# First stage, whole-array products: the last state sums, the gate and the finished result one step later in the next chunk

## The chip, the cores and the metric

The kernel runs on one core of a Trainium2 chip. The metric is the device time of one execution in microseconds, on that one core. Five engines with in-order instruction queues work side by side: TensorE (PE, matrix products; its weight loads are PEld), VectorE (DVE), ScalarE (ACT), GpSimd (POOL) and SyncE (SP), which here only issues DMAs. They meet at semaphores only: an instruction that waits holds back everything behind it on its own engine.

## The reference, cut to what matters

Four layers follow one another on an input of 8 images, 128 channels, 64 x 64 pixels. The change lies in the first, and there in the part that is a selective state-space layer over the 4096 pixels of each image:

```
xz = tn @ in_w + in_b;  xs, z = split(xz)
xc = silu(conv1d(xs))                                   # 128 channels
dbc = xc @ xproj_w                                      # dt, B (16), C (16)
dt = softplus(dbc[..., :R] @ dt_w + dt_b)
dA = exp(dt[..., None] * A)                             # 16 states per channel
dBx = dt[..., None] * Bm[:, :, None, :] * xc[..., None]
def step(h, inp):                                       # along the pixels
    h = dA_t * h + dBx_t
    return h, einsum('bdn,bn->bd', h, C_t)
y = ys + xc * D_ssm
y = y * silu(z)
out = y @ out_w + out_b
x_id_out = t + out
```

Besides it a 3 x 3 convolution (`hw`) of the other 64 channels is computed in the same pass, both go through a ReLU, and a residual is added. The layers behind it (a row and column propagation, a grouped convolution and a deformable convolution) are not touched.

## The kernel before, in words

The first stage (`layer0`) walks over 64 chunks of 512 pixels (`CH`), 8 per image, with the 128 channels on the partitions. A chunk has 16 steps (`NS`), one for each of the 16 states n. For each state:

- PE spreads row n of B over all partitions into a PSUM ring of four, `m_pB` (`spread_B`, L841). At step n it does so for state n + 3.
- DVE multiplies it by dt * x (`product`, L963, into `m_pB`), and runs the recurrence over the 512 pixels (L973, a scan).
- ACT makes the decay, exp(dt * A_n) (`decay`, L896), also three states ahead.
- POOL multiplies the state by C (`weigh`, L935), into a ring of eight (`NHC`).
- PE adds the weighed state into the PSUM bank `m_pY` with an identity matrix (`sum_state`, L830).

Once per chunk, `m_pY` first gets the direct term xc * D from ACT (`direct_term`, L884; it may only be written when the chunk before has been read out of the bank). The first sum of the chunk waits for it (`s.dterm`). When all 16 sums are in, DVE multiplies the bank by the gate silu(z) (`gated`, L955), PE projects it onto the output (`project_out`, L835), ACT adds the bias and takes the ReLU (`result` on ACT, L889), POOL adds the residual (`result` on POOL, L940), SP stores it, and ACT takes sums for a later normalisation (`statistics`, L902 and L905).

The next chunk's own inputs are prepared inside the same 16 steps ("parts ahead"): PE has eight products for it (the three taps of the one-dimensional convolution L570, the gate input L576, B and C L579, dt L583, the centring L559, the variance L563), and six of the 3 x 3 convolution (`taps`, L847 to L852). ACT's parts are, among others, `silu` (L641 and L644: xc from the three taps, then the gate from the gate input, with a table load for Silu before and one back for Exp and Ln behind, L645), `dt argument` (L649 to L653), `round B, C` (L657, L660) and `log` (L664 to L667). POOL's are `rest of B, C` (L680, released by L660), `softplus` (L685, L688), `dt` (L692), `dt * x` (L697) and `normalise` (L676).

What order all this has on an engine is written by hand: a table for each engine (`PE_AT`, `ACT_AT`, `POOL_AT`, `CONV_AT`, `SUM_AT`, `LATE_SUM_AT`) says at which step a part stands, and the `chunk` function of each engine puts the rest in place with tests such as `if n == 3`. Within a step PE has, in this order: the spread of B, a late sum of the chunk before, the projection, the chunk's own sums, a convolution product, the parts ahead. ACT has in a step: the decay, then the direct term, the result, the statistics, then the parts ahead. `silu` stands at step 3 of ACT.

A wait is `after(engine, semaphore, k, lag)`, which waits until the event number k - lag has happened.

Of the kernel before, what the change touches and what calls it, by code (L numbers as in the profile page):

```python
# [39 lines left out]
def after(eng, sem, k, lag=0):  # L40


    eng.wait_ge(sem, k + (1 + CREDIT - lag))


def apart(eng, passed):

    eng.sem_inc(passed, 1)
# [408 lines left out]
def layer0(nc, G, x_dram, x1_dram, c_dram):  # L457
# [8 lines left out]
    with ExitStack() as ctx:  # L466
# [52 lines left out]
        def sem(name):  # L519
# [27 lines left out]
        POOL_AT = {7: ["rest of B, C"], 9: ["softplus"], 10: ["dt"], 11: ["dt * x"], 13: ["normalise"]}  # L547
        TWO_AHEAD = ("norm", "halo", "centre", "variance", "deviation", "normalise")
        CONV_AT = {9: 1, 11: 1, 12: 1, 13: 1, 14: 1, 15: 1}
        SUM_AT = {4: (0, 1), 6: (2, 3), 7: (4, 5), 8: (6,), 9: (7,), 10: (8,), 11: (9,), 12: (10,), 13: (11,), 14: (12,),  # L550
                  15: (13,)}
        LATE_SUM_AT = {0: 14, 1: 15}

        def front_pe(g, b, c, what):
            pe, par = nc.tensor, c % 2
# [172 lines left out]
        with nc.Block() as block:  # L728
# [95 lines left out]
            @block.tensor  # L824
            def _(pe):
                def sum_state(g, n):
                    after(pe, s.HC, NS * g + n)
                    if n == 0:
                        after(pe, s.dterm, g)
                    pe.matmul(pY[:], G.ident, hc[:, n % NHC, :], start=False, stop=(n == NS - 1),  # L830
                              skip_group_check=True).then_inc(s.sum, 1)

                def project_out(g, c):
                    after(pe, s.y, g)
                    pe.matmul(pO[:], T.out[:], sz[:, c % 4, :], start=False, stop=True).then_inc(s.out, 1)  # L835

                def spread_B(g, n, par):
                    if n == 0:
                        after(pe, s.blo, g)
                    after(pe, s.S, NS * g + n, NB)  # L840
                    pe.matmul(pB[:, n % NB, :], T.pick[:, n:n + 1].to_broadcast([P, P]), bcs[:, par, :],  # L841
                              start=True, stop=True).then_inc(s.B, 1)

                def taps(g, c):
                    out = pO[:].rearrange("p (h w) -> p h w", w=W)
                    after(pe, s.fin, g, 1)
                    yield pe.matmul(pO[:], T.direct[:], xnc[:, c % 4, :], start=True, stop=False)  # L847
                    after(pe, s.xn, g)
                    for k in range(3):
                        yield pe.matmul(out, T.pairs[:, k, :], xn[:, c % 2, 0:ROWS, k:k + W], start=False, stop=False)  # L850
                    for k in range(2):
                        yield pe.matmul(out, T.low[:, k, :], xn[:, c % 2, 2:2 + ROWS, 2 * k:2 * k + W], start=False, stop=False)  # L852

                def chunk(g, b, c, prev, parts_ahead):
                    tap = taps(g, c)
                    for n in range(NS):
                        if n + 3 < NS:
                            spread_B(g, n + 3, c % 2)
                        else:
                            spread_B(g + 1, n + 3 - NS, 1 - c % 2)  # L860
                        if prev and n in LATE_SUM_AT:
                            sum_state(g - 1, LATE_SUM_AT[n])
                        if prev and n == 3:
                            project_out(g - 1, c - 1)
                        for k in SUM_AT.get(n, ()):
                            sum_state(g, k)
                        for _ in range(CONV_AT.get(n, 0)):
                            next(tap)
                        parts_ahead(n)

                def finish(g, b, c):
                    for k in LATE_SUM_AT.values():
                        sum_state(g, k)
                    project_out(g, c)
                pe.matmul(pY[:], G.ident, G.small[:, 0:CH], start=True, stop=True).then_inc(s.border, 1)
                program(pe, PE_AT, chunk, front_pe, finish, lambda: [spread_B(0, n, 0) for n in range(3)])

            @block.scalar
            def _(act):
                after(act, s.border, 0)  # L880

                def direct_term(g, c):
                    after(act, s.y, g, 1)
                    act.activation(pY[:], xc[:, c % 2, :], ACT.Copy, scale=T.D[:, 0:1]).then_inc(s.dterm, 1)  # L884

                def result(g, b, c):
                    after(act, s.out, g)
                    after(act, s.squares, 2 * g, 1)
                    act.activation(fin[:], pO[:], ACT.Relu, bias=T.fin_b[:, 0:1]).then_inc(s.fin, 1)  # L889

                def decay(g, n, par):
                    m = NS * g + n
                    if n == 0:
                        after(act, s.dt, g)
                    after(act, s.S, m, NDA)
                    act.activation(dA[:, n % NDA, :], dt[:, par, :], ACT.Exp, scale=T.A[:, n:n + 1]).then_inc(s.dA, 1)  # L896

                def statistics(g, b, c):
                    after(act, s.add, g)
                    apart(act, s.passed)  # L900
                    x = res[:, c % 2, :]
                    act.activation(fin[:], x, ACT.Copy, accum_out=G.sums[:, bass.ds(b, 1), 0, c:c + 1].rearrange("p o c -> p (o c)")).then_inc(s.squares, 1)  # L902
                    after(act, s.squares, 2 * g)
                    apart(act, s.passed)
                    act.activation(fin[:], x, ACT.Square,  # L905
                                   accum_out=G.sums[:, bass.ds(b, 1), 1, c:c + 1].rearrange("p o c -> p (o c)")).then_inc(s.squares, 1)

                def chunk(g, b, c, prev, parts_ahead):
                    for n in range(NS):
                        if n < NS - LEAD:  # L910
                            decay(g, n + LEAD, c % 2)
                        else:
                            decay(g + 1, n + LEAD - NS, 1 - c % 2)
                        if n == 3:
                            direct_term(g, c)
                        if prev and n == 4:
                            result(*prev)
                        if prev and n == 13:
                            statistics(*prev)
                        parts_ahead(n)  # L920

                def finish(g, b, c):
                    result(g, b, c)
                    statistics(g, b, c)
                program(act, ACT_AT, chunk, front_act, finish, lambda: [decay(0, n, 0) for n in range(LEAD)])

            @block.gpsimd
            def _(pool):
                def weigh(g, n):
                    m = NS * g + n  # L930
                    after(pool, s.S, m)
                    if n % 4 == 0:
                        pool.wait_ge(s.C[n // 4], 16 * g + 16)
                    after(pool, s.sum, m, NHC)
                    pool.tensor_tensor(hc[:, n % NHC, :], h[:, n, :], Cb[:, n, :], ALU.mult).then_inc(s.HC, 1)  # L935

                def result(g, b, c):
                    pool.wait_ge(s.res[c % 2], 8 * g + (16 - 8 * (c % 2)))
                    after(pool, s.fin, g)
                    pool.tensor_tensor(res[:, c % 2, :], res[:, c % 2, :], fin[:], ALU.add).then_inc(s.add, 1)  # L940

                def chunk(g, b, c, prev, parts_ahead):
                    for n in range(NS):
                        weigh(g, n)
                        if prev and n == 6:
                            result(*prev)
                        parts_ahead(n)
                program(pool, POOL_AT, chunk, front_pool, result)

            @block.vector  # L950
            def _(dve):
# [5 lines left out]
                def chunk(g, b, c, prev, parts_ahead):  # L957
# [7 lines left out]
                    for n in range(NS):  # L965
                        m = NS * g + n
                        if n + 1 < NS:
                            product(n + 1)
                        after(dve, s.U, m)
                        after(dve, s.dA, m)  # L970
                        if n % 4 == 0:
                            after(dve, s.HC, m + 3, NS)
                        dve.tensor_tensor_scan(h[:, n, :], dA[:, n % NDA, :], pB[:, n % NB, :],  # L973
                                               T.zero[:, 0:1] if c == 0 else h[:, n, CH - 1:CH],
                                               ALU.mult, ALU.add).then_inc(s.S, 1)
                        if prev and n == 2:
                            gated(*prev[0::2])

                def finish(g, b, c):
# [822 lines left out]
```

## Time and profile before

| what | value |
|---|---|
| median of 3 runs | 6994.85 us (6993.02 to 6999.82) |
| the profiled execution | 6999.36 us, its span 6997.3 us |
| first stage | from the first scan at 105.9 us to about 2130 us |
| PE, share of the span | 87% busy |
| DVE, ACT, POOL | 76%, 50%, 59% busy |

The span holds three stages with different limits, so shares of the whole span say little about the first. The page's 40 slices show it: from the second to the twelfth slice PE stands at 9 tenths and more, DVE at 9, ACT at 7 to 8, POOL at 8 to 9; then POOL falls to nothing, when the propagation stage begins. The chain of work that ended last covers only the last per cent of the span and does not reach the first stage. So what the change touches is read from views of a stretch between 700 and 1400 us, in the middle of the stage, and from the order in time of a single chunk.

### The profile page before, as it was taken

The page shows a single profiled execution, that of the slowest core. Times are in us where ns is not written, and L with a number is a line of the kernel's source. Part 1 is how long each engine was busy: PE and PEld are TensorE (multiplying, and loading weights), DVE is VectorE, ACT ScalarE, POOL GpSimd, SP SyncE. Part 2 cuts the span into 40 slices and gives each one's busy share as a digit, 9 for nine tenths or more (in the row PEclk, how much of TensorE's full clock was granted, in tenths as well). Part 3 has the DMA queues.
Part 4 walks back from the last instruction along what each step waited for, and adds up shares of the span by engine and source line. Part 5 has one row for each costly group of instructions (what it writes and reads, how often), then busy time and mean ns, then how long its engine had stood idle before and what let it go on. Part 6 is the DMA issues. An engine that isn't in the chain of part 4 may idle for free. (4 is left out here: it accounts for less than half of the span.)

```text
span 6997.3 us, 95468 instructions
## 1 busy us (share of the span) xinstructions
PE 6068.4 (87%) x20859; PEld 3295.5 (47%) x20859; DVE 5351.2 (76%) x12727; ACT 3497.7 (50%) x6735; POOL 4112.6 (59%) x3869
## 2 busy tenths in 40 slices
PE   5999999999997999999998988888888878787653
PEld 2444444444445888888886332323232323232221
DVE  6999999999994555566665478787878787787767
ACT  4878887878883111122221355454545455555444
POOL 4999998989892000010000177777777777777774
PEclk9999999999998999999999999998998989898755
DMA  5455444444442000000001478787878787878778
GB/s 193 169 181 178 169 166 169 169 166 172 163 172 99 0 3 0 0 0 0 0 0 57 129 235 251 229 258 221 266 220 268 205 274 212 270 218 257 221 210 292
DMA packets 426207, 1131.00 MB, mean 162 GB/s; under 512 B 62372, under 2 KB 194802, under 8 KB 385394
## 3 DMA queue, kind: packets, MB, share of 16 engines
q0 software_dynamic: 187200, 629.56, 30.2%
q1 hardware_dynamic: 238520, 496.79, 20.7%
q14 instruction: 406, 3.33, 0.2%
q8 instruction: 81, 1.33, 0.1%
HBM read 997.65 MB, written 128.46 MB: 161 GB/s over the span
## 5 line engine op out<-in xcount | busy, mean ns | idle before, releaser
L1236 POOL DMA_INDIRECT d_ring<-corner_table,d_idx_now x2304 | 2214.7, 961 | 871.7 <-issue 722.4
L1283 ACT ACTIVATE d_mix<-d_ring,d_w_now 128x128 f32<-128x128 f32 x2304 | 888.1, 398 | 1261.6 <-DMA d_ring<-corner_table,d_idx_now 1173.1
L935 POOL TENSOR_TENSOR X<-X 128x512 f32<-128x512 f32 x1024 | 1289.6, 1277 | 181.3 <-DVE X L973 177.7
L243 PE MATMUL prop_ps<-prop_parts,prop_w_hi 128*128 128x496 f32 (+2 forms) x4536 | 1145.4, 397 | 0.0
L1430 PE MATMUL d_ps_s<-small,d_mix 128*128 128x128 f32 x2304 | 592.9, 337 | 625.0 <-DVE d_mix L1608 617.3
L973 DVE TENSOR_TENSOR_SCAN X<-X,m_pB 128x512 f32<-128x512 f32 x896 | 1132.2, 1269 | 0.0
L1608 DVE SCALAR_TENSOR_TENSOR d_acc<-d_ring,d_w_now,d_mix 128x128 f32<-128x128 f32 x2304 | 759.9, 356 | 412.2 <-ACT d_mix L1283 404.8
L830 PE MATMUL m_pY<-X,small 128*128 128x512 f32 x2048 | 1030.7, 600 | 30.6 <-POOL X L935 27.6
L209 ACT ACTIVATE prop_parts<-X 128x256 fp32r (+1 forms) x512 | 276.6, 541 | 1337.3 <-DVE X L269 1336.8
L1430 PEld LDWEIGHTS d_ps_s<-small,d_mix 128*128 128x128 f32 x2304 | 317.8, 149 | 1258.3 <-DVE d_mix L1608 855.4
L243 PEld LDWEIGHTS prop_ps<-prop_parts,prop_w_hi 128*128 128x128 f32 x4536 | 820.3, 189 | 162.7
L841 PE MATMUL m_pB<-m_bcs,m_pick 128*128 128x512 f32 x1027 | 816.5, 796 | 0.0
L963 DVE TENSOR_TENSOR m_pB<-m_dtx,m_pB 128x512 f32<-128x512 f32 x1024 | 693.9, 678 | 125.3 <-PE m_pB L841 106.1
L896 ACT ACTIVATE X<-m_dtv,m_A 128x512 f32<-128x512 f32 x1027 | 688.6, 713 | 102.8 <-POOL m_dtv L692 81.4
L1369 PE MATMUL d_ps_out<-d_samp,d_dcn_w 128*128 128x512 f32 x1152 | 728.9, 720 | 0.0
L1608 DVE SCALAR_TENSOR_TENSOR d_acc<-d_ring,d_w_now,d_acc 128x128 f32<-128x128 f32 x2304 | 698.5, 348 | 7.5 <-issue 7.5
L1608 DVE SCALAR_TENSOR_TENSOR d_mix<-d_ring,d_w_now,d_acc 128x128 f32<-128x128 f32 x2304 | 688.8, 340 | 0.0
L238 PE MATMUL prop_ps<-prop_parts,prop_w_lo 128*128 128x248 f32 (+2 forms) x4536 | 629.2, 283 | 26.5 <-ACT prop_parts L209 26.5
L238 PEld LDWEIGHTS prop_ps<-prop_parts,prop_w_lo 128*128 128x128 f32 x4536 | 617.5, 189 | 71.8 <-ACT prop_parts L209 29.4
L1420 PE MATMUL l_ps_a<-d_xn,d_off_w 128*27 128x512 f32 x1152 | 605.9, 650 | 5.4 <-ACT d_om L1341 5.4
L830 PEld LDWEIGHTS m_pY<-X,small 128*128 128x128 f32 x2048 | 373.6, 189 | 414.0 <-issue 215.3
L252 DVE TENSOR_TENSOR prop_parts<-X,prop_parts 128x256 fp32r<-128x256 f32 x512 | 267.3, 522 | 366.6 <-ACT prop_parts L209 366.4
(231 smaller groups left out, 7139.3 us busy)
## 6 DMA issues: line engine op xcount, KB each, us to landing
X<-c_scratch SPq DMA_DIRECT2D x256, 1024.0 KB, 5.1
corner_table<-d_tT SPq DMA_DIRECT2D x512, 128.0 KB
d_ring<-corner_table,d_idx_now POOLq DMA_INDIRECT x2304
X<-in_x SPq DMA_DIRECT2D x8, 2048.0 KB, 15.5
m_res<-in_x SPq DMA_DIRECT2D x64, 256.0 KB, 4.6
x_scratch<-m_res SPq DMA_DIRECT2D x64, 256.0 KB, 2.0
X<-x_scratch SPq DMA_DIRECT2D x8, 2048.0 KB, 9.5
x_scratch<-X SPq DMA_DIRECT2D x8, 2048.0 KB, 9.2
```

The source lines that it names most:

```text
L238: pe.matmul(ps[s][:, 1, :, a:b], w_lo[:, d % 2, k * P:(k + 1) * P], hi[s][:, :, PAD + a + k - MID:PAD + b + k - MID], start=(k == MID), st ...
L243: mm = pe.matmul(ps[s][:, :, :, a:b], w_hi[:, d % 2, k * P:(k + 1) * P], parts[s][:, :, :, PAD + a + k - MID:PAD + b + k - MID], start=Fal ...
L830: pe.matmul(pY[:], G.ident, hc[:, n % NHC, :], start=False, stop=(n == NS - 1), skip_group_check=True).then_inc(s.sum, 1)
L841: pe.matmul(pB[:, n % NB, :], T.pick[:, n:n + 1].to_broadcast([P, P]), bcs[:, par, :], start=True, stop=True).then_inc(s.B, 1)
L935: pool.tensor_tensor(hc[:, n % NHC, :], h[:, n, :], Cb[:, n, :], ALU.mult).then_inc(s.HC, 1)
L963: dve.tensor_tensor(pB[:, n % NB, :], dtx[:, c % 2, :], pB[:, n % NB, :], ALU.mult).then_inc(s.U, 1)
L973: dve.tensor_tensor_scan(h[:, n, :], dA[:, n % NDA, :], pB[:, n % NB, :], T.zero[:, 0:1] if c == 0 else h[:, n, CH - 1:CH], ALU.mult, ALU. ...
L1236: pool.indirect_dma_start(out=ring[:, m % RING, :], out_offset=None, in_=flat, in_offset=bass.IndirectOffsetOnAxis(ap=idx_now[:, c % 2, m: ...
L1283: act.activation(R[:, k % 3, t, :], ring[:, m % RING, 0:P], ACT.Copy, scale=w_now[:, c % 2, 4 * m:4 * m + 1]).then_inc(s_r0, 1)
L1369: pe.matmul(ps_out[:], dcn_w[:, k, :], samp[:, k % 3, :], start=(k == 0), stop=(k == TAPS - 1)).then_inc(s_dcn, 1)
L1430: pe.transpose(ps_s[k % 3][:, t, :], R[:, k % 3, t, :], G.ident).then_inc(s_turn, 1)
L1608: dve.scalar_tensor_tensor(R[:, k % 3, t + j, :] if corner == 3 else acc[:, t + j, :], ring[:, m % RING, corner * P:(corner + 1) * P], w_n ...
```

## The change

Everything that finishes a chunk moves one step (of 16) further into the next chunk, and the residual addition on POOL two steps:

- PE: sums 0 and 1 at step 5 instead of 4; sums 11 and 12 at steps 14 and 15 instead of 13 and 14, none at step 13; sums 13, 14 and 15 at steps 0, 1, 2 of the next chunk (before: sum 13 at step 15, then 14 and 15 at steps 0 and 1). The projection at step 4 instead of 3.
- DVE: the gate behind scan 3 instead of scan 2.
- ACT: the direct term at step 4 instead of 3, the result at 5 instead of 4.
- POOL: the residual addition behind weighed state 8 instead of 6.

```
-        SUM_AT = {4: (0, 1), 6: (2, 3), 7: (4, 5), 8: (6,), 9: (7,), 10: (8,), 11: (9,), 12: (10,), 13: (11,), 14: (12,),
-                  15: (13,)}
-        LATE_SUM_AT = {0: 14, 1: 15}
+        SUM_AT = {5: (0, 1), 6: (2, 3), 7: (4, 5), 8: (6,), 9: (7,), 10: (8,), 11: (9,), 12: (10,), 14: (11,), 15: (12,)}
+        LATE_SUM_AT = {0: 13, 1: 14, 2: 15}
...
-                        if prev and n == 3:
+                        if prev and n == 4:
                             project_out(g - 1, c - 1)
...
-                        if n == 3:
+                        if n == 4:
                             direct_term(g, c)
-                        if prev and n == 4:
+                        if prev and n == 5:
                             result(*prev)
...
-                        if prev and n == 6:
+                        if prev and n == 8:
                             result(*prev)
...
-                        if prev and n == 2:
+                        if prev and n == 3:
                             gated(*prev[0::2])
```

On ACT, around the direct term of one chunk (names: `m_pY` is the bank of sums, `m_xc` and `m_sz` the two outputs of `silu`, `X<-m_dtv,m_A` the decays). Before:

```order
L604 ACTIVATE m_un<-m_un 128x2 [waits m_cv,m_u]
L896 ACTIVATE X<-m_dtv,m_A 128x512 [waits m_S] x2
L884 ACTIVATE m_pY<-m_xc,m_D 128x512 [waits m_y]
L641 ACT_TABLE_LOAD [waits m_dtx,m_dterm]
L641 ACTIVATE m_xc<-m_pf,m_scan_b 128x512 [waits m_cv]
L644 ACTIVATE m_sz<-m_pf,m_in_b 128x512 [waits m_out,m_z]
L645 ACT_TABLE_LOAD
L896 ACTIVATE X<-m_dtv,m_A 128x512 [waits m_S]
L889 ACTIVATE m_fin<-m_pO,m_finb 128x512 [waits m_squares_summed,m_out]
```

and now:

```order
L604 ACTIVATE m_un<-m_un 128x2 [waits m_cv,m_u]
L896 ACTIVATE X<-m_dtv,m_A 128x512 [waits m_S] x2
L641 ACT_TABLE_LOAD [waits m_dtx,m_dterm]
L641 ACTIVATE m_xc<-m_pf,m_scan_b 128x512 [waits m_cv]
L644 ACTIVATE m_sz<-m_pf,m_in_b 128x512 [waits m_out,m_z]
L645 ACT_TABLE_LOAD
L896 ACTIVATE X<-m_dtv,m_A 128x512 [waits m_S]
L884 ACTIVATE m_pY<-m_xc,m_D 128x512 [waits m_y]
L896 ACTIVATE X<-m_dtv,m_A 128x512 [waits m_S]
L889 ACTIVATE m_fin<-m_pO,m_finb 128x512 [waits m_squares_summed,m_out]
```

The direct term has gone behind the two Silu activations, the table load after them and one decay; `m_cv` is given by the third tap on PE, `m_z` by the gate input.

On PE, from the end of the gate input of the next chunk to the product for dt (`m_pB` is the spread of B, `m_pO` the projection, `m_pY` the sums). Before:

```order
L576 MATMUL m_pf<-m_un,m_inz 128x512 [waits m_u,m_lnv]
L841 MATMUL m_pB<-m_bcs,m_pick 128x512 [waits m_S]
L835 MATMUL m_pO<-m_sz,m_out 128x512 [waits m_y]
L841 MATMUL m_pB<-m_bcs,m_pick 128x512 [waits m_S]
L830 MATMUL m_pY<-X,small 128x512 [waits m_dterm,m_HC]
L830 MATMUL m_pY<-X,small 128x512 [waits m_HC]
L841 MATMUL m_pB<-m_bcs,m_pick 128x512 [waits m_S]
L579 MATMUL m_pf<-m_xc,m_bc 128x512 [waits m_xc]
L583 MATMUL m_pf<-m_xc,m_dt 128x512 [waits m_xc,m_sz]
```

and now:

```order
L576 MATMUL m_pf<-m_un,m_inz 128x512 [waits m_u,m_lnv]
L841 MATMUL m_pB<-m_bcs,m_pick 128x512 [waits m_S] x2
L835 MATMUL m_pO<-m_sz,m_out 128x512 [waits m_y]
L841 MATMUL m_pB<-m_bcs,m_pick 128x512 [waits m_S]
L830 MATMUL m_pY<-X,small 128x512 [waits m_dterm,m_HC]
L830 MATMUL m_pY<-X,small 128x512 [waits m_HC]
L579 MATMUL m_pf<-m_xc,m_bc 128x512 [waits m_xc]
L583 MATMUL m_pf<-m_xc,m_dt 128x512 [waits m_xc,m_sz]
```

Between the gate input and the first sum there is one spread of B more than before, and the two sums now stand directly ahead of the products for B, C and dt.

## Rows read from the trace of the kernel before

**Rows 1.** Busy time by stretch: start:end, length, then PE, PEld, DVE, ACT, POOL, clock, DMA.
```profile
700.00:1050.00 350.00, 343.29 (x863) 160.61 (x863) 325.07 (x365) 281.62 (x466) 316.47 (x255) 1.00 0.49 168
```
**Rows 2.** Waits, 700 to 1400 us: engine, line <- releaser: total us, times, longest.
```profile
ACT m_pY L884 <- DVE m_sz L955: 77.5, 22, 3.9
...
PEld m_pY L830 <- POOL X L935: 60.3, 112, 0.9
```
**Rows 3.** Groups of instructions, 1020 to 2112 us, ACT: the direct term.
```profile
L884 ACT ACTIVATE m_pY<-m_xc,m_D 128x512 f32<-128x512 f32 x35 | 24.2, 692 | 125.1 <-DVE m_sz L955 125.1
```
**Rows 4.** Timeline of PE: start, us, engine, line, operation, count [idle before].
```profile
1056.78 1.02 PE L830 MATMUL m_pY<-X,small 128*128 128x512 f32 x2
...
1059.59 1.02 PE L576 MATMUL m_pf<-m_un,m_inz 128*128 128x512 f32 x2
...
1061.76 1.88 PE L830 MATMUL m_pY<-X,small 128*128 128x512 f32 x4
...
1064.57 1.02 PE L583 MATMUL m_pf<-m_xc,m_dt 128*128 128x512 f32 x2
1065.02 0.80 PE L841 MATMUL m_pB<-m_bcs,m_pick 128*128 128x512 f32 x1
...
1066.97 0.80 PE L841 MATMUL m_pB<-m_bcs,m_pick 128*128 128x512 f32 x1
...
1078.97 0.79 PE L841 MATMUL m_pB<-m_bcs,m_pick 128*128 128x512 f32 x1
1080.02 1.12 PE L830 MATMUL m_pY<-X,small 128*128 128x512 f32 x2 [0.25 <-POOL X L935]
...
1081.43 0.80 PE L841 MATMUL m_pB<-m_bcs,m_pick 128*128 128x512 f32 x1
```
**Rows 5.** Timeline of ACT, the same chunk, and the direct term 33 chunks later.
```profile
1058.56 0.69 ACT L884 ACTIVATE m_pY<-m_xc,m_D 128x512 f32<-128x512 f32 x1 [3.87 <-DVE m_sz L955]
...
1061.15 0.68 ACT L644 ACTIVATE m_sz<-m_pf,m_in_b 128x512 f32<-128x512 f32 x1
1061.85 1.28 ACT L645 ACT_TABLE_LOAD   x1
1063.15 0.72 ACT L896 ACTIVATE X<-m_dtv,m_A 128x512 f32<-128x512 f32 x1
1063.78 0.67 ACT L889 ACTIVATE m_fin<-m_pO,m_finb 128x512 f32<-128x512 f32 x1
...
1065.62 0.69 ACT L649 ACTIVATE m_ea<-m_pf,m_dtb 128x512 f32<-128x512 f32 x1
...
1067.78 0.59 ACT L660 ACTIVATE m_bcf<-m_pf 80x512 f32<-80x512 f32 x1
...
2104.11 0.69 ACT L884 ACTIVATE m_pY<-m_xc,m_D 128x512 f32<-128x512 f32 x1 [3.86 <-DVE m_sz L955]
```
**Rows 6.** Timeline of DVE, the same chunk: the gate and the scan behind it.
```profile
1057.84 0.69 DVE L955 TENSOR_TENSOR m_sz<-m_pY,m_sz 128x512 f32<-128x512 f32 x1 [0.93 <-PE m_pY L830]
...
1059.04 1.27 DVE L973 TENSOR_TENSOR_SCAN X<-X,m_pB 128x512 f32<-128x512 f32 x1
```
**Rows 7.** Timeline of POOL: the end of one chunk, then the next one's middle.
```profile
1053.19 6.19 POOL L935 TENSOR_TENSOR X<-X 128x512 f32<-128x512 f32 x5
...
1069.67 1.26 POOL L680 TENSOR_TENSOR m_bcs<-m_bcf,m_bcs 32x512 fp32r<-32x512 f32 x1
...
1076.22 1.27 POOL L935 TENSOR_TENSOR X<-X 128x512 f32<-128x512 f32 x1
...
1078.68 1.28 POOL L935 TENSOR_TENSOR X<-X 128x512 f32<-128x512 f32 x1
```
**Rows 8.** Timeline of SP's DMA queue, the chunk before that one.
```profile
1036.86 0.35 SPq L759 DMA_DIRECT2D x_scratch<-m_res  x1
...
1039.32 16.73 SPq L769 DMA_DIRECT2D X<-c_scratch  x4
```
**Rows 9.** The page's DMA issues: the loads of C, KB each, us to landing.
```profile
X<-c_scratch SPq DMA_DIRECT2D x256, 1024.0 KB, 5.1
```

## The prediction

> **What bounds the kernel now.** I read the stretches first: in the middle of the first stage PE is busy for 343.29 of 350 us at full granted clock, more than any other engine [rows 1]. Then the period of a chunk: the direct term on ACT comes once per chunk; 35 of them lie in the stretch of [rows 3], so 33 chunks lie between 1058.56 and 2104.11 [rows 5], and a chunk takes 1045.55 / 33 = 31.68 us.
>
> How much of that is PE's own work? Two sums, a spread, the product for B and C, then dt: from the start of sum 0 to the start of dt are 2.81 us, three f32 products and one spread. A whole step with two f32 products and one spread takes 1066.97 - 1065.02 = 1.95 us [rows 4]. So an f32 product takes 0.86 us and a spread 0.23. A chunk has 31 f32 products (16 sums, 8 parts ahead, 6 of the convolution, 1 projection) and 16 spreads: 26.66 + 3.68 = 30.34 us. The other 1.34 us are stalls. The waits name them: PE's weight loads for the sums wait for POOL's weighed states, ACT's direct term for the gate [rows 2]. Only the first costs time. In the timeline the step from 1078.97 to 1081.43 takes 2.46 us instead of 1.95, because sum 11 waits for weighed state 11 [rows 4]; the step behind it (sum 12) is as long. That is 1.02 of the 1.34. ACT's 3.87 us in front of the direct term [rows 5] are spare time: the sum that needs it starts 3.20 us after it began.
>
> **What the change removes.** Sums 11 and 12 come a step later, so their stalls should go: -1.02. Shifting work between steps does not change the 30.34.
>
> **What it adds on ACT and PE.** Here lies the price. Before, the direct term was ahead of `silu` in ACT's queue; now it stands behind both Silu activations, a table load and a decay. The second Silu waits for the gate input on PE. So sum 0 now hangs on the gate input. Counted from the start of the gate input:
> - It is ready for ACT 1.05 later (as dt at 1064.57 releases ACT at 1065.62 [rows 4, 5]).
> - From that Silu to the load are 0.70, from the load to the decay 1.30, from the decay to the next instruction 0.63; that one is now the direct term. It takes 0.69 [rows 5]. Then 0.06 until PE starts (weighed state 11 ends at 1079.96 [rows 7], its sum starts at 1080.02 [rows 4]). Sum: 4.43 us.
> - PE needs from the gate input to sum 0 1061.76 - 1059.59 = 2.17 now, plus one more spread, 0.23: 2.40.
>
> PE thus stalls 2.03 us per chunk. A product that has waited also holds the next one back: from the late sum 11 to the next spread are 1.41 us [rows 4], against 0.86 + 0.45 = 1.31, so 0.10 more. The gate on DVE is no rival release: it comes 1.06 after the start of sum 15 and lasts 0.69 [rows 4, 6], and sum 15 now starts two products, 1.72 us, before the gate input, so it is over about when the gate input begins. Nor is the spread just ahead of sum 0: it needs the scan behind the gate, which ends 2.47 us after the gate starts [rows 6], some two microseconds before sum 0 can go.
>
> Behind the waiting sum on PE are sum 1, the products for B, C and dt, and all later spreads, which DVE waits for. `dt argument`, rounding and POOL's preparation therefore slip with it.
>
> **What it adds on POOL.** The residual addition moves from behind state 6, where POOL waits for scans anyway, to behind state 8, in the crowded part. Does that make a sum late? From the start of dt on PE: 1.05 to ACT; 1065.62 to 1067.78 and 0.59 more to the rounded C, 2.75 [rows 5]; a hand-over of 0.06; from `rest of B, C` to weighed state 10 now 6.55, and 1.23 for the addition (two operations take 1078.68 - 1076.22 = 2.46); the state itself 1.27; 0.06 to PE [rows 7]. Sum: 12.97. PE gets from dt to sum 10 in 0.45 + 6 x 1.95 + 0.64 = 12.79 (0.64 is what a step leaves ahead of its sum: 1.95 - 0.86 - 0.45). So sum 10, whose step is unchanged, waits 0.18, and 0.10 follow. Sum 11 then comes 0.96 + 2 x 0.86 + 2 x 0.23 = 3.14 behind it, state 11 only 2.46 behind state 10; sum 12 another 1.95, state 12 another 2.46: 5.09 against 4.92, so it is in time by 0.17.
>
> **SP.** The store behind the addition stands ahead of the store and the loads of the next C, so these go late too. From the start of the gate on DVE: gate input 0.66, sum 0 5.1, dt 7.8, `rest of B, C` 11.6; then it, state 8 and the addition, 1.3 each: the addition ends at 15.5. The loads go out 2.46 after the store [rows 8], at some 18. Landing takes 5.1 [rows 9], two at once at most 10.2: until 28.2. They are wanted when POOL reaches state 0: state 10 starts at 11.6 + 7.8 = 19.4, the row of five states that begins with state 14 starts 8.65 later (1053.19 + 31.68 - 1076.22), and state 0 is its third, 2.5 in [rows 7]: 30.6. Hidden; without that cover a load would cost its own delay, up to 5 us a chunk.
>
> **Sum.** 30.34 + 2.03 + 0.10 + 0.18 + 0.10 = 32.75 us per chunk, 1.07 more than now; 64 chunks give 68.5 us. The profiled execution took 6999.36, so 7067.9 by its clock; it lay 4.5 above the median, so about 7063. The unknown: whether the two waits add or overlap (lower end: the stall at sum 0 alone, 32.47, +50 us; upper end: the 0.32 us of today's small stalls, 1.34 - 1.02, stay as well, 33.07, +89 us). I take the sum, as most of it is one queue's length in measured rows.
>
> One rule speaks for a dearer path. The row shows the load 0.70 us after the Silu started, 0.02 after it ended, and the decay 0.02 after the load's end [rows 5]: 1.30 in all. The Trainium skill (ScalarE: Activation LUTs, What ACT_TABLE_LOAD costs) states 1283 ns for a load and some 1380 ns of drain at each switch of sets. With that drain on the path the sum would be 64 x 1.38 = 88 us higher; the trace agrees on the load and shows no drain here, so I leave it out.
>
> **Rivals.**
> 1. Faster. The direct term is in time after all, since ACT has idle time to spare [rows 2], and only the POOL stalls go: 30.34 + 0.28 = 30.62, -1.06 x 64 = -68, 6927 us. Against it: ACT's queue is in order, and its spare time lies ahead of the Silu, not behind it. It decides if ACT's path takes less than the 2.40 us of PE.
> 2. No change: the wait at sum 0 is about 1 us, half of the sum above, and takes exactly the place of the stalls removed; about 6995. It would need the path from the gate input to the direct term shorter by a table load, which the rows do not offer.
> 3. Much slower by POOL: the addition makes states 10, 11 and 12 all late by half a microsecond, as 11 and 12 are today, on top of the wait at sum 0: 1.02 more per chunk, 65 us on 7063, 7128. For it: sum 12 has only 0.2 us of room. Against: each late sum gives the next one time.
> 4. Much slower by the table load: a switch right behind a wait costs a second load's time, 1.28 us, 82 us more, 7145. Against: the load follows its Silu, and the decay the load, within 0.02 us [rows 5]. It is the case that the Trainium skill's rule above would bring.
>
> **How the numbers follow.** The forecast, sum 0 waiting some 2 us, has 0.80, with its own range of 7045 to 7084; faster 0.07; no change 0.05; the two dearer ones 0.05 and 0.03. A measurement of this kernel tells 0.2%, 14 us, from no change. The forecast's whole range and both dearer rivals are slower than that: 0.88; the same 0.05; faster 0.07. The range for 8 in 10 is a little wider than the forecast's own, 7035 to 7098.
>
> **What would show it.** Right: PE's waits have a line for the sums released by ACT's direct term, some 2 us in each chunk; the wait of ACT's direct term for the gate is gone, and ACT waits instead in front of a Silu for PE; the steps of sums 11 and 12 are back at 1.95, sum 10 has a short wait; the direct term comes every 32.7 us; the later stages are unchanged. Wrong: no wait on the direct term in PE's list (rival 1); sums 11 and 12 still waiting for POOL (rival 3); a gap around the second table load (rival 4); a wait of POOL for a load of C (SP's cover gone).

## The result, and the profile after

The changed kernel takes 7164.91 us (median of 8 runs, 7159.96 to 7175.1) against 6994.52 for the kernel before beside it: a ratio of 1.0244 with a 95% interval of 1.0233 to 1.0255. So it is slower, as predicted, but by 170 us instead of 68. The profiled execution took 7153.49 us (span 7151.4), 154.1 more than that of before. All of it arises in the first stage: POOL's last residual addition there starts at 2296.08 us instead of 2136.81, 159 later, and the stages behind it take 5 us less.

First the busy times of the same stretch (columns as in [rows 1]):

```profile
700.00:1050.00 350.00, 328.80 (x801) 153.31 (x800) 306.23 (x339) 262.55 (x430) 293.43 (x237) 0.97 0.43 153
```

PE, busy for 343.29 us before [rows 1], has lost 14.5 us of these 350, and its granted clock reads 0.97 instead of 1.00: two losses, not one. The waits between 700 and 1400 us (columns as in [rows 2]) name the first:

```profile
POOL m_bcs L680 <- ACT m_bcf L660: 72.2, 21, 4.2
...
ACT m_xc L641 <- PE m_pf L570: 43.9, 16, 2.8
PE m_pY L830 <- ACT m_pY L884: 37.5, 20, 2.0
PEld m_pY L830 <- POOL X L935: 34.2, 100, 0.7
```

PE now waits for the direct term, 20 times for 1.9 us. The weight loads' wait for POOL has shrunk from 60.3 to 34.2 us [rows 2]. ACT no longer waits for the gate (77.5 us there); it waits in front of a Silu for the third tap. ACT's timeline in one chunk (columns as in [rows 4]) has the new path in one piece:

```profile
1064.14 0.69 ACT L641 ACTIVATE m_xc<-m_pf,m_scan_b 128x512 f32<-128x512 f32 x1 [2.76 <-PE m_pf L570]
1065.00 0.69 ACT L644 ACTIVATE m_sz<-m_pf,m_in_b 128x512 f32<-128x512 f32 x1 [0.17 <-PE m_pf L576]
1065.70 1.28 ACT L645 ACT_TABLE_LOAD   x1
1067.00 0.72 ACT L896 ACTIVATE X<-m_dtv,m_A 128x512 f32<-128x512 f32 x1
1067.62 0.67 ACT L884 ACTIVATE m_pY<-m_xc,m_D 128x512 f32<-128x512 f32 x1
```

Silu waits for the gate input; load, decay and direct term follow without a gap; the direct term ends at 1068.3. PE's timeline of that chunk, of its sums 10 to 12, and of the chunk behind it, from the gate input on:

```profile
1063.94 1.02 PE L576 MATMUL m_pf<-m_un,m_inz 128*128 128x512 f32 x2
...
1068.44 3.56 PE L830 MATMUL m_pY<-X,small 128*128 128x512 f32 x4 [1.93 <-ACT m_pY L884]
1071.79 1.16 PE L579 MATMUL m_pf<-m_xc,m_bc 128*128 128x512 f32 x2
1072.79 1.02 PE L583 MATMUL m_pf<-m_xc,m_dt 128*128 128x512 f32 x2
...
1084.94 0.80 PE L841 MATMUL m_pB<-m_bcs,m_pick 128*128 128x512 f32 x1
1085.81 1.13 PE L830 MATMUL m_pY<-X,small 128*128 128x512 f32 x2
...
1088.32 0.79 PE L841 MATMUL m_pB<-m_bcs,m_pick 128*128 128x512 f32 x1
1088.95 1.02 PE L830 MATMUL m_pY<-X,small 128*128 128x512 f32 x2
...
1090.26 0.80 PE L841 MATMUL m_pB<-m_bcs,m_pick 128*128 128x512 f32 x1
1090.90 1.02 PE L830 MATMUL m_pY<-X,small 128*128 128x512 f32 x2
...
1098.47 1.02 PE L576 MATMUL m_pf<-m_un,m_inz 128*128 128x512 f32 x2
...
1102.98 1.96 PE L830 MATMUL m_pY<-X,small 128*128 128x512 f32 x4 [1.92 <-ACT m_pY L884]
1104.77 1.02 PE L579 MATMUL m_pf<-m_xc,m_bc 128*128 128x512 f32 x2
1105.63 1.02 PE L583 MATMUL m_pf<-m_xc,m_dt 128*128 128x512 f32 x2
```

In both chunks sum 0 starts 4.50 us after the gate input (4.43 was predicted) and PE has stood for 1.92 or 1.93. But behind the same wait the two chunks differ: from sum 0 to dt are 4.35 us in the first and 2.65 in the second. The two sums and the product for B and C took 1.70 us longer, with no wait in between. The granted clock (the column behind POOL) says why:

```profile
1060.00:1065.80 5.80, 5.80 (x17) 2.84 (x15) 5.25 (x7) 2.83 (x5) 5.80 (x5) 1.00 0.60 219
1066.50:1068.40 1.90, 0.01 (x1) 0.00 (x0) 1.90 (x3) 1.89 (x4) 1.44 (x2) 1.00 0.94 227
1068.40:1071.80 3.40, 3.36 (x5) 1.33 (x6) 2.66 (x3) 1.73 (x3) 2.40 (x3) 0.54 0.01 4
1074.00:1080.00 6.00, 6.00 (x17) 2.91 (x16) 5.71 (x7) 5.97 (x11) 3.09 (x3) 1.00 0.00 0
```

It is full ahead of the wait and in it, 0.54 over the sums behind the wait, so near its lower level (1.2 of 2.4 GHz) for almost all of that stretch, and full again soon after. In the second chunk it stays at 1.00. Of the 62 intervals between the gate inputs at 145.10 and 2262.17 us, 40 have a long piece from sum 0 to dt (3.96 to 4.35 us), and each of these falls lengthens its interval by about 1.70.

There is a third loss at the turn of an image, once in eight chunks. ACT there, and PE behind it:

```profile
1195.98 1.34 ACT L896 ACTIVATE X<-m_dtv,m_A 128x512 f32<-128x512 f32 x2 [3.52 <-issue]
...
1201.77 1.28 ACT L641 ACT_TABLE_LOAD   x1 [2.42 <-PE m_pf L570]
```

```profile
1201.44 1.02 PE L576 MATMUL m_pf<-m_un,m_inz 128*128 128x512 f32 x2
...
1205.12 0.49 PE L841 MATMUL m_pB<-m_bcs,m_pick 128*128 128x512 f32 x1 [0.66 <-DVE X L973]
1206.99 1.98 PE L830 MATMUL m_pY<-X,small 128*128 128x512 f32 x4 [1.38 <-ACT m_pY L884]
```

ACT stands for 3.5 us at the turn of the loop. In the first chunk of a pass the table load ahead of Silu itself waits for the third tap, where it otherwise comes early. So sum 0 lies 5.55 us behind the gate input instead of 4.50.

The account of these 62 intervals (31.66 us on average before, 34.15 after, 154.4 us in all): where the clock stays a chunk takes 32.84, 1.18 more than before, 62 x 1.18 = 73.2; the clock adds 40 x 1.70 = 68.0; the 13.2 left are seven turns of an image at just under 2 us. This is the account of the two profiled executions; the medians lie 170 us apart, 16 more.

### The profile page after: what moved, and what is told of

Its sections match the earlier page's. It is cut to its first block and busy times, and to the rows that moved or that the text cites. A ratio compares the mean times of both kernels' runs of the same rounds, so it can differ in the third digit from the quotient of the medians.

```text
span 7151.4 us, 95468 instructions
## 1 busy us (share of the span) xinstructions
PE 6119.6 (86%) x20859; PEld 3317.9 (46%) x20859; DVE 5377.8 (75%) x12727; ACT 3500.3 (49%) x6735; POOL 4107.8 (57%) x3869
## 5 line engine op out<-in xcount | busy, mean ns | idle before, releaser
L830 PE MATMUL m_pY<-X,small 128*128 128x512 f32 x2048 | 1070.0, 621 | 124.2 <-ACT m_pY L884 120.8
L841 PE MATMUL m_pB<-m_bcs,m_pick 128*128 128x512 f32 x1027 | 773.6, 763 | 5.5 <-DVE X L973 5.2
```

## The experiments

The theory after the result: (a) the direct term behind Silu makes PE wait for 1.92 us; (b) this idle lets the clock fall, which costs 1.70 in about two of three chunks; (c) the image's turn adds about 13 us. The rivals: the long piece from sum 0 to dt comes from something other than the idle; or the loss comes from the other moves, POOL's above all. Each ratio is to the kernel before, run beside it; "the changed kernel" is the one predicted. All diffs are against it where nothing else is said.

**The wait filled with work.** Two products whose result nobody reads are added between the projection and sum 0.

```
+                        if n == 5:
+                            after(pe, s.xc, g + 1)
+                            for _ in range(2):
+                                pe.matmul(pf[0][:], T.bc[:], xc[:, 1 - c % 2, :], start=True, stop=True)
```

> The changed kernel with two additional products on PE just ahead of sum 0 (the product for B and C computed twice more into its own bank, where the real one overwrites it): 1.72 us of work in the 2.0 us in which PE waits. Theory (the clock falls because PE stands still there): the wait shrinks to some 0.3 us, sum 0 starts as late as before (4.5 us behind the gate input), but sum 0 to dt takes 2.65 us in every chunk instead of 4.35 in most, and the granted clock stays at full; period 32.84, time 7087 us (7070 to 7100). Rival 1 (the slow products behind the wait have another cause): unchanged at 7165. Rival 2 (the extra products cost their own time): 7165 + 64 x 1.72 = 7275.

Measured: 7098.94 us (7085.97 to 7101.25), ratio 1.0134 [1.0117, 1.0151]: with more work than the changed kernel it is 1.1% faster by the two ratios. PE's timeline (the line numbers have moved by four):

```profile
1034.99 1.02 PE L576 MATMUL m_pf<-m_un,m_inz 128*128 128x512 f32 x2
...
1037.39 1.88 PE L868 MATMUL m_pf<-m_xc,m_bc 128*128 128x512 f32 x4
1039.49 1.96 PE L830 MATMUL m_pY<-X,small 128*128 128x512 f32 x4 [0.23 <-ACT m_pY L888]
...
1042.14 1.02 PE L583 MATMUL m_pf<-m_xc,m_dt 128*128 128x512 f32 x2
```

Sum 0 still comes 4.50 behind the gate input, so ACT's path is untouched; only the idle is gone, but for 0.23. In every chunk sum 0 to dt takes some 2.65 us, and the period is 32.84 (at a turn of an image 33.72 and 33.94, so 1.98 more per image). The stretch that read 0.97 in the changed kernel reads, in the same columns:

```profile
700.00:1050.00 350.00, 345.49 (x871) 162.28 (x870) 316.43 (x351) 269.69 (x440) 301.44 (x243) 1.00 0.44 158
```

The granted clock is full. The 62 intervals take 67.7 us less than in the changed kernel: the clock's 68.0. This settles (b), and sizes (c) at 7 x 1.98 = 13.9.

**The direct term alone, one step later**, all else as before (the diff is against the kernel before):

```
-                        if n == 3:
+                        if n == 4:
                             direct_term(g, c)
```

> The kernel before with one line changed: on ACT the direct term at step 4 instead of 3, so behind the Silu block, while every sum, the gate, the result and the residual addition stay where they were. Theory (this one move is enough): PE waits 2.2 us at sum 0 (4.43 instead of 2.17 us behind the gate input), sums 11 and 12 are in time since all ahead of them slips, the clock falls in part of the chunks; period 32.7 and 34.4, time 7060 to 7180, middle 7145. Rival (the later sums and the later gate make the loss): unchanged, 6995.

Measured: 7181.0 us (7178.63 to 7182.73), 1.0251 [1.0234, 1.0268].

```profile
1036.41 1.02 PE L576 MATMUL m_pf<-m_un,m_inz 128*128 128x512 f32 x2
...
1040.92 3.12 PE L830 MATMUL m_pY<-X,small 128*128 128x512 f32 x4 [2.17 <-ACT m_pY L884]
...
1045.48 1.02 PE L583 MATMUL m_pf<-m_xc,m_dt 128*128 128x512 f32 x2
```

This one line costs by itself as much as the whole change, and the time lies just above the range expected. With one spread less ahead of sum 0 the wait is 2.17, and the clock falls in 46 of 62 chunks.

**POOL's addition alone at step 8** (against the kernel before):

```
-                        if prev and n == 6:
+                        if prev and n == 8:
                             result(*prev)
```

> The kernel before with one line changed: the residual addition on POOL behind weighed state 8 instead of 6; all sums, the gate and the direct term where they were. Theory (the ring of before runs over the gate, DVE's scans, POOL from state 6 or 7 to 12, and PE from sum 12 to 15; behind state 6 the addition fills time in which POOL waits for a scan, behind state 8 it does not): the ring gets 0.5 us longer, sums 11 and 12 wait as today and sum 10 more; period 32.2, time 7028 us (7010 to 7045). Rival (POOL has the room): 6995.

Measured: 7049.8 us (7046.13 to 7054.0), 1.0061 [1.0044, 1.0078], a little above the range expected. The period is 32.20, as expected, with turns of an image at about 33.5, which the expectation lacked. PE at sum 10:

```profile
1029.22 0.80 PE L841 MATMUL m_pB<-m_bcs,m_pick 128*128 128x512 f32 x1
1030.62 1.12 PE L830 MATMUL m_pY<-X,small 128*128 128x512 f32 x2 [0.60 <-POOL X L935]
```

So this move costs 0.54 a chunk by itself. In the changed kernel, where dt too is later, sum 10 waits for only 0.23.

**The direct term ahead of the decay** of its step:

```
+                        if n == 4:
+                            direct_term(g, c)
                         if n < NS - LEAD:
...
-                        if n == 4:
-                            direct_term(g, c)
```

> The changed kernel, but at step 4 of ACT the direct term stands ahead of that step's decay, so 0.63 us earlier in the queue, still behind the Silu block. Theory (PE's wait is the queue ahead of the direct term, and the granted clock falls only when the wait is long): gate input to sum 0 takes 3.87 us instead of 4.50, the period without a fall of the clock 32.21 instead of 32.84. Whether the clock still falls after a wait of some 1.3 us instead of 1.92 is open: if never, 7050 us (7035 to 7065); if as often as in the changed kernel, another 1.70 us in two chunks of three, 7120 (7105 to 7135). Rival (the wait is not set by that queue): 7165 and 4.50 as before.

Measured: 7062.49 us (7047.26 to 7065.64), 1.0079 [1.0062, 1.0096].

```profile
1051.53 1.02 PE L576 MATMUL m_pf<-m_un,m_inz 128*128 128x512 f32 x2
...
1055.42 1.96 PE L830 MATMUL m_pY<-X,small 128*128 128x512 f32 x4 [1.32 <-ACT m_pY L884]
```

The decay's 0.6 us come off the wait one for one (period 32.21), and behind an idle of 1.32 the clock never fell, in none of 62 chunks. By the two ratios 0.63 us off a chunk's path saved 1.65% of the time of before, some 115 us. In the two traces the 62 intervals take 106.6 us less: 62 x 0.63 = 39.1 are the path itself, and the 67.5 left are the clock that no longer falls.

**The direct term back at step 3**, ahead of Silu, all other moves kept:

```
-                        if n == 4:
+                        if n == 3:
                             direct_term(g, c)
```

> The changed kernel with one line taken back: on ACT the direct term stands at step 3 again, ahead of the two Silu activations; all else stays as changed. Theory (the direct term behind the Silu block is the whole loss: PE waits at sum 0, and its clock falls in that wait): PE's wait on the direct term is gone, gate input to sum 0 takes 2.4 us instead of 4.5, sum 0 to dt 2.65 in every chunk, the granted clock stays at full; what is left is PE's own 30.34 us and 0.3 at sum 10, period 30.6, time 6927 us (6910 to 6945). Rival (finishing a step later is itself too late, or the residual addition crowds POOL): the period stays above 32 and the time above 7080.

Measured: 7034.65 us (7029.94 to 7043.36), 1.0044 [1.0027, 1.0061]: slower than before, not faster. PE's wait at sum 0 and the fall of the clock are gone (2.42 from the gate input to sum 0), yet the period is 31.66, not the 30.6 expected. The expectation missed that the gate comes a step later now, and that the direct term, which waits for it, holds up all of ACT behind it. ACT (in the middle of an image, then in the first chunk of one), POOL and PE:

```profile
1044.56 0.69 ACT L884 ACTIVATE m_pY<-m_xc,m_D 128x512 f32<-128x512 f32 x1 [3.90 <-DVE m_sz L955]
...
1145.39 0.69 ACT L884 ACTIVATE m_pY<-m_xc,m_D 128x512 f32<-128x512 f32 x1 [6.87 <-DVE m_sz L955]
```

```profile
1054.37 1.27 POOL L680 TENSOR_TENSOR m_bcs<-m_bcf,m_bcs 32x512 fp32r<-32x512 f32 x1 [1.32 <-ACT m_bcf L660]
```

```profile
1060.03 1.12 PE L563 MATMUL m_pf<-m_sq,small 128*128 128x512 f32 x2 [0.65 <-ACT m_sq L627]
...
1063.51 1.12 PE L830 MATMUL m_pY<-X,small 128*128 128x512 f32 x2 [0.17 <-POOL X L935]
```

Everything behind the direct term on ACT is late: POOL gets the rounded C 1.32 after it was ready for it, PE waits 0.65 for the squares (the product for the variance), and sum 10 waits for POOL. That explains the period, but 31.66 is also the period of before. The loss against it lies at the turns of an image: the two intervals there take 3.0 to 5.9 us more than two others, 34 us in seven turns; all 62 intervals together are 33.6 us longer than before. There the direct term waits 6.87 us for the gate, which stands behind DVE's fourth scan of the new image, and DVE had stood for 3.95 us ahead of that image's first product. Why it stood so long was not tested.

**The same, with ACT's result at step 7**, to take one activation out of that path (the edit above, and):

```
-                        if prev and n == 5:
+                        if prev and n == 7:
                             result(*prev)
```

> The first experiment (direct term back at step 3 of ACT) with one more edit: on ACT the result stands at step 7 instead of 5, behind the dt argument. Theory (with the direct term back, ACT waits 3.9 us for the gate, which now comes a step later, and then works without a pause until the Square that the variance product waits for; from there PE works without a pause to sum 15 and the gate: this ring is 31.66 us): taking the 0.57 us of the result out of ACT's part does not shorten the ring, since the result moves to behind the dt argument but stays ahead of the Square; dt goes out to POOL 0.57 earlier, and the period stays within 0.1 us of 31.66, the time within 15 us of the first experiment's 7035. Rival (it is the path over dt, rounding and POOL that sets the period): 31.1 us, 6999 us.

Measured: 7020.66 us (7013.14 to 7030.92), 1.0017 [1.0007, 1.0027]; the period is 31.25.

```profile
1047.31 1.13 PE L563 MATMUL m_pf<-m_sq,small 128*128 128x512 f32 x2 [0.65 <-ACT m_sq L627]
...
1049.82 0.80 PE L841 MATMUL m_pB<-m_bcs,m_pick 128*128 128x512 f32 x1
1050.46 1.02 PE L830 MATMUL m_pY<-X,small 128*128 128x512 f32 x2
```

The period fell by 0.41, so the stated theory, that the period would stay, was wrong: the late path ran through the result, the rounding and POOL to sum 10, which is now on time; the rival, 31.1, was nearer. The wait for the squares stays. The period is below that of before, and yet the kernel is no faster: again the turns of an image cost it, 37 us in seven.

**The first sums behind dt.** The direct term stays behind Silu; sums 0 and 1 go to step 6, so that the products for B, C and dt come first on PE.

```
-        SUM_AT = {5: (0, 1), 6: (2, 3), 7: (4, 5), 8: (6,), ...
+        SUM_AT = {6: (0, 1, 2, 3), 7: (4, 5), 8: (6,), ...
```

> The changed kernel, the direct term left at step 4 of ACT, but sums 0 and 1 on PE at step 6 with sums 2 and 3, behind the products for B, C and dt. Theory (it is only the order of sum 0 against the direct term that counts, and the gate's Silu is the start of that path): PE comes to sum 0 4.35 us after the gate input, the direct term is done at 4.45, so the wait is under 0.3 us; dt goes out 1.7 us earlier than sum 0 and POOL's preparation with it, so sum 10 does not wait; period 30.5, time 6917 us (6900 to 6945). Rival (POOL's ring of eight is then full, because state 8 needs sum 0): POOL waits for sum 0, time above 6995.

Measured: 6963.88 us (6956.74 to 6964.93), 0.994 [0.9924, 0.9957]: faster than the kernel before.

```profile
1039.29 1.02 PE L576 MATMUL m_pf<-m_un,m_inz 128*128 128x512 f32 x2
...
1042.56 1.02 PE L583 MATMUL m_pf<-m_xc,m_dt 128*128 128x512 f32 x2
...
1043.80 3.67 PE L830 MATMUL m_pY<-X,small 128*128 128x512 f32 x8
```

Sum 0 comes as late as in the changed kernel, 4.51 behind the gate input, but PE fills the time with products that do not need the direct term, and dt comes at 3.27 instead of 7.16 (8.85 where the clock fell). The period is 30.69 where 30.5 was expected, near PE's own 30.34. So the gain that the late sums make room for is there, about 1 us a chunk. The expected 6917 was too good by 47 us: it lacked the turns of an image (31.6 and 32.4, 2.6 above two chunks, 18 in all), the period is 0.19 longer (12), and the kernel before took 9 us more in the runs beside it; the other 8 stay open.

**The same, with the direct term ahead of the decay** (the edit of `SUM_AT` above and this one):

```
+                        if n == 4:
+                            direct_term(g, c)
                         if n < NS - LEAD:
```

> The second experiment (sums 0 and 1 at step 6 of PE) with the direct term ahead of the decay at step 4 of ACT. Theory: the direct term is done 3.87 us behind the gate input, PE comes to sum 0 after 4.35, so the last wait on it goes (0.15 us per chunk, and about 1 us at each image's first chunk, where the table load waits for the taps); period 30.5, time 6947 us (6935 to 6960). Rival (what is left in the second experiment has another cause): 6964, as there.

Measured: 6968.29 us (6965.12 to 6972.45), 0.9942 [0.9926, 0.9959], period 30.70. No gain, as the rival said: where the wait is filled, a shorter path on ACT is worth nothing.

**The first sums behind dt, and POOL's addition back at step 6** (the edit of `SUM_AT`, and on POOL):

```
-                        if prev and n == 8:
+                        if prev and n == 6:
                             result(*prev)
```

> The second experiment (sums 0 and 1 at step 6 of PE) with the residual addition on POOL back behind weighed state 6. Theory (in the second experiment no sum waits long for POOL, so POOL's place for the addition is off the ring there): the period stays at 30.69 us, the time at 0.993 to 0.995 of the kernel before. Rival (the addition behind state 8 still costs there what it costs alone, 0.5 us a chunk, hidden in small waits): period 30.4 or less, 0.990 or less.

Measured: 6954.71 us (6951.47 to 6957.54), 0.9937 [0.992, 0.9954], period 30.54. Its intervals overlap those of the version with the addition at step 8, so which of the two is faster stays open. The ratio lies in the range expected, but the period did not stay: it is 0.15 us shorter, a part of the 0.54 that the move costs alone. Both beat the kernel before and the changed one:

```profile
700.00:1050.00 350.00, 347.76 (x885) 166.01 (x884) 333.86 (x376) 290.25 (x479) 324.00 (x261) 1.00 0.49 170
```

PE is busy for 347.76 of 350 us there; little is left to win by order alone.

## Why the prediction was wrong in size

- **What it removes, -1.02: right.** From the spread to sum 11 are 1088.95 - 1088.32 = 0.63 us, to sum 12 1090.90 - 1090.26 = 0.64, as in an undisturbed step.
- **The wait at sum 0, 2.03: right in place and length.** 4.50 from the gate input against 4.43. The wait of ACT for the gate is gone, and one in front of Silu has come, as it said.
- **Sum 10 late by 0.18: right.** 1085.81 - 1084.94 = 0.87, which is 0.23 above 0.64. The period that follows from these terms, 32.75, was measured as 32.84 wherever the clock stayed.
- **PE's own 30.34 us: the step that failed.** It took the products at the duration they have "at full granted clock [rows 1]" and carried that into a kernel with a new hole in PE's work. The row was of a PE that itself never stood longer than 1.2 us in the stretch of [rows 2]. In 40 of 62 chunks the own work took 1.70 more. The trace of before did not show whether one wait of 2 us a chunk is enough for this, but it showed the lower clock (0.50) in a later stage, where PE waits for DVE up to 2.3 us at a time (columns as in [rows 1]):

```profile
6600.00:6680.00 80.00, 49.17 (x96) 18.51 (x96) 55.27 (x198) 34.14 (x83) 60.51 (x64) 0.50 0.73 210
```

So the upper end of the range should have held a lower clock behind the wait. Had the three products behind the wait run at half speed in every chunk, that would have been 64 x 3 x 0.86 = 165 us more, by the 0.86 read from [rows 4]; such a rival was missing.

- **The sum, 64 equal chunks: failed too, by 14 us.** It took one chunk for all. The turn of an image, where ACT stands in the kernel before as well (3.3 us, twice between 700 and 1400 us), was never read. Before, the two intervals there took 31.77 and 31.73 us, so it cost next to nothing. That ACT's 3.87 us of spare time [rows 5] covered it is argued, not shown: with the direct term back ahead of Silu, and as much spare time on ACT, a turn costs up to 5.9 us.
- **The rivals.** Not faster (1) and not the same (2): the path takes 4.50, not less than 2.40. POOL (3) is excluded, as sums 11 and 12 are on time. The table load (4) costs 1.30 from its start to the decay's, 0.02 of it behind the load. The Trainium skill (ScalarE: Activation LUTs, What ACT_TABLE_LOAD costs) states some 1380 ns of drain at each switch of sets; the trace shows none behind the wait either. The 7145 of this rival is near the result by chance; the mechanism isn't there.
- **SP and the loads of C: right.** POOL's wait in front of its preparation names ACT's rounded C (72.2 us, 21 times), no load.

Open stays why the clock falls in one chunk and not in the next behind the same 1.92 us. Executions of the changed kernel differ by more, 15 us from end to end, than those of before, 8 us; that their number of falls differs would explain it, but only one execution was profiled. Open is also what at the turn of an image (ACT's standstill, the table load that waits, or the late start of DVE) makes how much of the 2 us.

## What to carry to other kernels

A wait put into an engine that was busy without a break can cost more than its length if that engine is TensorE: ask whether the products behind it still run at the clock from which their durations were read, and bound the sum by the lower level. Before moving an instruction later on an in-order engine, look at what it will stand behind and what can run on the waiting engine meanwhile: here two sums placed behind the products for B, C and dt, which did not need the late value, turned a loss of 170 us into a gain of 40. And read the seam of the outer loop as well as its middle: here it was all but free before, cost 2 us after the change, and up to 5.9 us in a version whose middle was as fast as before.

## What the runs showed of the hardware

- Apart from the first chunk of an image, TensorE's granted clock fell to its lower level behind idle times of 1.92 to 1.95 us (39 of 55 chunks) and of 2.16 to 2.19 us (42 of 55), never behind 1.31 to 1.34 or 0.21 to 0.24 (0 of 55 each). Length alone did not decide: one idle of 2.98 us in the changed kernel, in the first chunk of its second image, brought no fall (1.00 from 387.2 to 389.9 us). In the chunk shown it was still full in the idle itself (1.00 from 1066.5 to 1068.4 us), low over the products behind it (0.54), and full again from 1074 us on. That the two levels are 1.2 and 2.4 GHz, and that idleness leads to the lower, is also what the Trainium skill states (TensorE: Matmul & The Clock Gate, What's actually happening).
- Such a fall cost about 1.70 us each time, nearly as much as the wait that brought it on.
- Adding two unused products to each chunk made the kernel 1.1% faster.
